# A six-stage decoder kernel: the copies of projected values move from ScalarE to VectorE

**Trace summary.** How to read it: one execution, slowest core, us unless ns; L and a number is a source line. 1 busy time by engine, 2 the same in 40 slices (tenths; PEclk the granted TensorE clock), 3 DMA queues, 4 the chain that set the end, 5 groups by cost and what they waited for, 6 DMA issues and landing times. The chain is left out here.

```text
span 3414.3 us, 54436 instructions
## 1 busy us (share of the span) xinstructions
PE 3027.6 (89%) x17844; PEld 2191.3 (64%) x17844; DVE 2118.5 (62%) x4069; ACT 1737.3 (51%) x4719; POOL 1558.6 (46%) x1101
## 2 busy tenths in 40 slices
PE   8997999999999992786798898998997889869999
PEld 6775555556555551333677787787876777757777
DVE  5444777777777764887667667767675666542221
ACT  4444666667666664544445444444443777631111
POOL 2222555555555550111477677677787444400000
PEclk9998999999999996898999999999998999979999
DMA  2111000000000003111422322322322211131100
GB/s 87 47 52 41 7 25 12 25 12 25 12 25 12 12 13 130 40 48 48 143 83 83 131 72 99 115 87 84 112 87 77 88 51 52 35 141 37 37 25 13
DMA packets 76091, 198.33 MB, mean 58 GB/s; under 512 B 5792, under 2 KB 7328, under 8 KB 72736
## 3 DMA queue, kind: packets, MB, share of 16 engines
q1 hardware_dynamic: 75936, 196.27, 16.9%
HBM read 162.56 MB, written 33.69 MB: 57 GB/s over the span
## 5 line engine op out<-in xcount | busy, mean ns | idle before, releaser
L1689 POOL TENSOR_TENSOR sb_terms<-sb_terms 128x1040 f32<-128x1040 f32 (+2 forms) x160 | 616.7, 3854 | 260.7 <-DVE sb_terms L1772 253.1
L815 POOL TENSOR_TENSOR ma_probs<-ma_probs,ma_rsum 128x512 f32<-128x512 f32 x512 | 523.0, 1040 | 402.3 <-DVE ma_rsum L835 400.3
L829 DVE TENSOR_REDUCE ma_negmax<-ma_scores 128x1 f32<-128x512 f32 x512 | 342.9, 675 | 135.9 <-PE ma_scores L1024 135.3
L925 ACT ACTIVATE ma_probs<-ma_scores,ma_negmax 128x512 f32<-128x512 f32 x512 | 359.7, 703 | 46.9 <-DVE ma_negmax L829 46.8
L1772 DVE TENSOR_SCALAR sb_terms<-sb_idx,sb_table 128x520 f32<-128x520 int32 x512 | 357.0, 767 | 41.1 <-DMA sb_idx<-in_tm_indices 39.2
L1034 PE MATMUL ma_work<-ma_ident,ma_probs 128*128 128x128 f32 x2048 | 270.8, 275 | 23.7 <-POOL ma_probs L815 17.1
L1034 PEld LDWEIGHTS ma_work<-ma_ident,ma_probs 128*128 128x128 f32 x2048 | 233.7, 141 | 81.7 <-ACT ma_probsT L954 39.0
L1970 PE MATMUL sb_ring<-sb_xnT_high,sb_w_high 128*128 128x512 f32 x512 | 211.9, 414 | 27.0 <-DVE sb_w_low L1729 25.5
L1045 PE MATMUL ma_obank<-ma_probsT,ma_v 128*64 128x512 f32 x1024 | 233.8, 598 | 1.5 <-DVE ma_oT_low L854 1.5
L1970 PE MATMUL sb_ring<-sb_xnT_low,sb_w_high 128*128 128x512 f32 x512 | 206.7, 404 | 0.0
L1970 PE MATMUL sb_ring<-sb_xnT_high,sb_w_low 128*128 128x512 f32 x512 | 206.6, 403 | 0.0
(11 more groups left out here) (379 smaller groups left out, 7741.4 us busy)
## 6 DMA issues: line engine op xcount, KB each, us to landing
sb_w_raw<-in_sb_packs SPq DMA_DIRECT2D x66, 768.0 KB, 4.6
sb_wv_raw<-in_sb_w_quads SPq DMA_DIRECT2D x16, 1024.0 KB, 6.3
sb_idx<-in_tm_indices SPq DMA_DIRECT2D x32, 260.0 KB, 5.1
looked_up<-sb_found SPq DMA_DIRECT2D x32, 260.0 KB, 5.0
tm_row_low<-looked_up SPq DMA_DIRECT2D x5, 1040.0 KB, 12.2
sa_x<-in_x SPq DMA_DIRECT2D x4, 1024.0 KB, 9.3
sa_xres<-in_x SPq DMA_DIRECT2D x4, 1024.0 KB, 7.4
stream<-sa_y SPq DMA_DIRECT2D x4, 1024.0 KB, 5.1
```

What stands on the lines that cost most here:

```text
L815: pool.tensor_tensor(probs[:, r, :], probs[:, r, :], rsum[:, r:r + 1].broadcast_to([P, D]), ALU.mult).then_inc(probs_ready, 1)
L829: dve.tensor_reduce(negmax[:, u % KEPT:u % KEPT + 1], scores[u % RING][:, :], AX.X, ALU.max, negate=True).then_inc(negmax_ready, 1)
L925: act.activation(probs[:, r, :], scores[u % RING][:, :], ACT.Exp, bias=negmax[:, r:r + 1], accum_out=sums[:, r:r + 1]).then_inc(exps_ready, 1)
L1689: pool.tensor_tensor(out, left, right, ALU.add).then_inc(sums_made, 1)
```

**Old kernel.**

| what | value |
|---|---|
| median of 3 runs | 3417.7 us (3417.64 to 3417.72) |
| profiled execution | 3416.05 us, span 3414.3 us |
| PE busy (TensorE) | 3027.6 us, 89% of the span |
| DVE busy (VectorE) | 2118.5 us, 62% |
| ACT busy (ScalarE) | 1737.3 us, 51% |
| POOL busy (GpSimd) | 1558.6 us, 46% |
| copies of V by ACT (L948) | 64, median 624 ns |

**Computes.**

```python
x = x + L0_xattn(layernorm(x), ctx)      # the second of six blocks
# L0_xattn: x, context (16, 128, 512); 8 heads of 64
xs, cs = swapaxes(x, 1, 2), swapaxes(context, 1, 2)      # (16, 512, 128)
q = xs @ W_q
k, v = split(cs @ W_kv, 2, axis=-1)                      # 8 heads of 64 each
attn = softmax((q * 64 ** -0.5) @ k.T)                   # per head, 512 x 512
out = (attn @ v).reshape(b, 512, 512) @ W_out + b_out    # (16, 512, 128)
return swapaxes(out, 1, 2)
```

**Change tried.** The function that copies projected values out of `ebank` into V, with its two waits, moves from ScalarE's program to VectorE's. It stays in steps 2 to 5. On ScalarE it stood ahead of the step's exponentials; on VectorE it stands behind the step's two row maxima and ahead of its probability copy.

```diff
--- before.py
+++ after.py
@@ -843,6 +843,11 @@
                     ins = dve.tensor_tensor(low, bank[:, :], high.bitcast(F32), ALU.subtract)
                 ins.then_inc(freed(b), 1)
 
+            def value_out(b, key):
+                made(dve, b, key)
+                dve.wait_ge(av_done, b * PAIRS + 2)
+                dve.tensor_copy(v[:, key[1], :, :].rearrange("p h d -> p (h d)"), ebank[:, :]).then_inc(e_free, 1)
+
             def probs_out(b, u):
                 bank, out, m = transposed(u)
                 dve.wait_ge(t_done, b * U + (u + 1))
@@ -893,8 +898,8 @@
                     if s + LOOK < STEPS or not last:
                         row_max(b, 2 * s + 5)
                     key = extra(s, last)
-                    if key is not None and key[0] != "V":
-                        low_part(b, key)
+                    if key is not None:
+                        (value_out if key[0] == "V" else low_part)(b, key)
                     probs_out(b, 2 * s + 1)
                     if s % T == 3 and not (first and s == 3):
                         pair_low(b if s > 3 else b - 1, (s // T - 1) % PAIRS)
@@ -942,11 +947,6 @@
                 made(act, b, key)
                 act.activation(high, bank[:, :], ACT.Copy, scale=SCALE if key[0] == "Q" else 1.0).then_inc(high_ready, 1)
 
-            def value_out(b, key):
-                made(act, b, key)
-                act.wait_ge(av_done, b * PAIRS + 2)
-                act.copy(v[:, key[1], :, :].rearrange("p h d -> p (h d)"), ebank[:, :]).then_inc(e_free, 1)
-
             def probs_out(b, u):
                 bank, out, m = transposed(u)
                 act.wait_ge(t_done, b * U + (u + 1))
@@ -971,8 +971,8 @@
                     if s % T == 3 and not (first and s == 3):
                         pair_out(b if s > 3 else b - 1, (s // T - 1) % PAIRS)
                     key = extra(s, last)
-                    if key is not None:
-                        (value_out if key[0] == "V" else high_part)(b, key)
+                    if key is not None and key[0] != "V":
+                        high_part(b, key)
                     if s + LOOK < STEPS or not last:
                         exps(b, 2 * s + 4)
                     probs_out(b, 2 * s)
```

**After the run.** Change in run time: +0.52%.

With the change the kernel takes 3436.84 us (median of 6 runs, 3426.2 to 3440.13) against 3417.71 us before (6 runs): a ratio of 1.0052, with a 95% interval of 1.0039 to 1.0064. It is slower by 0.5%, about 18 us by the ratio and 19 us between the two medians.

A forecast was written before the change was run, and what follows sets the result against it. TensorE, busy 924.21 of 980 us, was taken to bound the stage, with no idle time to win delays back; 1.6 us for each of 14 batches made 22 us, giving 3440 us, range 3422 to 3458 us.

The forecast's parts named there:

- The place: Around the value projections: moves between ScalarE and VectorE count only where TensorE, busy 924.21 of 980 us, waits for one.
- The VectorE work in a row: After the attend: 2.2, twice 3.1, then 1.9 us, 10.3 us in all; output projection 1.2 us later.
- The wait of the low part for ScalarE: Low part of the normed input may wait for ScalarE, running behind later maxima, up to 0.7 us more.
- The delay per batch: 1.6 us in each of 14 batches with both the wait and the next batch's preparation: 22 us.
- The block moved into VectorE's queue: 5.23 us wait ahead of a batch's first value copy moves to VectorE's queue, delaying a probability copy and layernorm step.
- The other side: If VectorE keeps up, TensorE sheds short waits at value copies, about 0.4 us a batch: 3412 us; chance of faster 0.12.

**Why the prediction was right.**

The forecast was 3440 us, slower by 22 us; measured were 3436.84 us and a ratio of 1.0052, about 18 us. The main cause, shown by the runs: behind the attend of each batch VectorE, with its work and its waits, now reaches the end of the fourth copy of projected values later than TensorE has done its own work, and TensorE's output projection needs the bank that this copy empties. Call the time from the scores behind the attend to that projection the stretch. In it VectorE was busy 5.86 of 9.30 us before and 10.04 of 10.81 us after, and TensorE alone needs 8.9 us. The 1.51 us times 14 batches are 21 us. Taking one low part of 0.61 us (of the next batch's normed input) and its wait of 0.65 us for ScalarE out of that stretch, with the change otherwise as it is, brought the kernel to 3417.30 us (ratio to before 1.0005). Taking also a probability copy and the layernorm step out of it gave 3410.92 us (0.9978), with all four copies still on VectorE.

- *The place.* The forecast did not go by the engines' shares in the stage (before, VectorE 71%, TensorE 94%) but by where TensorE would wait for the bank of the value copies. That step held: 24.4 us of new waits in the stage are for value copies, and only one other new wait, of 1.7 us, came up.
- *The VectorE work in a row, put at 10.3 us up to the end of the fourth copy.* In the trace after, from the first copy's start (475.87) to that end (486.50) it is 10.6 us, the wait for ScalarE included. Without the wait it is 10.0: the layernorm step was put at 1.00 us, as the trace of before has it, and took 0.54 us in its new place; the rest agrees within 0.3 us.
- *The wait of the low part for ScalarE, put at up to 0.7 us.* It is 0.65 us in the trace after. The delay per batch, put at 1.6 us, is 1.51 us. That it is so close is in part luck: the sum took the layernorm step 0.46 us too long, and only 0.4 us of the wait (1.6 less the 1.2 us of the work), 0.25 us too little.
- *The block moved into VectorE's queue.* It did move (5.23 us on ScalarE before, 3.16 us on VectorE after), and what stood behind it ran later. The Trainium skill, PSUM — Partial Sum Buffer, section "Engine vs sequencer instructions", calls these queues strict first in, first out; the trace agrees: the probability copy and the layernorm step, which need nothing of the attend, start at 476.48 and 477.08, right behind the blocked copy. But the forecast made the block the first cause, and there the runs correct it. With only the blocked copy on VectorE the kernel took 3410.09 us (0.9984); with only the other three on VectorE, and the block back on ScalarE, 3441.36 us (1.0066). On ScalarE the block delays exponentials, whose sums VectorE then waits for (2.94 us ahead of the first reciprocal in that run's stretch); so VectorE starts late with the block on either engine, and the three copies in the steps behind it make the loss. Letting the blocked work run during the attend gave back 0.82 of the 1.51 us a batch, at 3426.36 us, because it is work taken out of the stretch.
- *The other side: if VectorE kept up, TensorE would shed short waits at the value copies, about 0.4 us a batch, and the time would be 3412 us.* The size came true: wherever VectorE kept up, the stretch shrank from 9.30 to 8.87 or 8.88 us, and the kernel took 3410 to 3411 us. The reason did not, so the size was luck: before the change TensorE lost nothing at the value copies. Its projections start 0.89 to 0.91 us behind the scores ahead of them, and 0.89 or 0.90 us where VectorE kept up. It lost the time around its transposes, which start 1.02 and 0.88 us behind the first two projections of the stretch before, and 0.79 to 0.82 us where VectorE kept up. They waited for ScalarE's probability copies. The forecast had read the 0.37 us ahead of the third projection's weight load, put down to the value copy, as such a wait; the fourth projection's weight load has the same 0.37 us with no wait. The timeline of the kernel before:

```profile
474.83 0.86 PEld L1034 LDWEIGHTS ma_work<-ma_ident,ma_probs 128*128 128x128 f32 x8 [0.48 <-ACT ma_probsT L954]
...
479.55 0.19 PEld L1014 LDWEIGHTS ma_ebank<-ma_wkv_high,ma_ctx_split_high 128*128 128x128 f32 x1 [0.37 <-issue]
```

One other order of VectorE's queue, with the first copy behind the layernorm step and the later copies ahead of the row maxima, did not help: the kernel took 3434.62 us, with transposes waiting for late probabilities in place of projections waiting for a late bank.

**What to carry to other kernels.**

Before moving work between engines, add up what the receiving engine does, and what it waits for, between two points that the limiting engine must pass, here an attend and the next use of a bank; a mean of 72% over the stage hid a stretch of 93%. If that sum exceeds the limiting engine's own time, move a job that nothing needs soon out of the stretch: one low part and its wait gave back 1.21 of 1.51 us a batch here, while the one new order within the stretch that was tried only changed which consumer waited. A wait at the head of an engine's queue is cheap or dear by what stands behind it: with the other three copies elsewhere it cost nothing here, with them behind it letting two jobs go first gave back 0.82 us a batch. So put work that doesn't need the awaited event in front.

**What the runs showed of the hardware.**

The layernorm step (VectorE, one SBUF operand of 128x512 float32 and two columns) took 1.00 us before the change in 14 of its 15 executions in the loop over batches (0.93 us in the other), and 0.54 us in all 15 after it, for the same instruction. Where it took longer GpSimd was busy with a multiplication (the normalisation of probabilities); in the run that puts the first value copy behind the step, so that the step again runs during the attend, it is 1.00 us too. VectorE's timeline there:

```profile
471.15 1.00 DVE L131 TENSOR_SCALAR ma_xn<-ma_x,ma_ln_moments,ma_ln_rstd 128x512 f32<-128x512 f32 x1
```

GpSimd's timeline in the same kernel (window 470.9 to 472.4), the normalisation that was running when the step started, the second of two back to back:

```profile
470.83 1.04 POOL L815 TENSOR_TENSOR ma_probs<-ma_probs,ma_rsum 128x512 f32<-128x512 f32 x1
```

GpSimd's timeline in the kernel after, where the step starts at 477.08 with GpSimd idle between 473.94 and 477.77:

```profile
471.91 2.03 POOL L815 TENSOR_TENSOR ma_probs<-ma_probs,ma_rsum 128x512 f32<-128x512 f32 x2
477.77 2.04 POOL L815 TENSOR_TENSOR ma_probs<-ma_probs,ma_rsum 128x512 f32<-128x512 f32 x2 [3.82 <-DVE ma_rsum L835]
```

GpSimd's multiplication takes 1.04 us, and a pair 2.04 us, with the step or without it, so it is VectorE that lost the time. The step starts inside the multiplication and ends 0.28 us after it (472.15 against 471.87). So it is in all 75 executions of the loop, in five kernels, that took 0.93 to 1.10 us: whatever the step's own time, its end follows GpSimd's. One that started 0.82 us into a multiplication, and so only 0.22 us ahead of its end, lost nothing (0.54 us, the first of the loop in the kernel after). The Trainium skill, SBUF — State Buffer, section "Who interferes with whom", says that a VectorE tensor_scalar which uses both port pairs excludes GpSimd, and that whoever comes second waits; the trace agrees, with 0.46 us lost behind a GpSimd instruction that had started 0.32 us earlier. That the ports are the reason was not tried here.

The same value copy out of the bank took 0.68 us on VectorE (the median of 64 in the kernel after). On ScalarE it took 0.59 us (the median of 48 in the run that left three copies a batch there) and 0.62 us in the kernel before (64).
